# Low parts on GpSimd in the last batch, a second pair of probability buffers, and weight splits moved later in a fused perceiver layer

### What is the reference?

```python
def reference(x, ctx, w_q, w_kv, w_out, b_out, ...):
    # 1. cross attention, 16 heads of 64; ctx is 32 x 1601 x 192
    q = layernorm(x) @ w_q
    k, v = split(ctx @ w_kv, 2)
    attn = softmax(q_h @ k_h.T * 64 ** -0.5)
    x = x + (attn @ v_h, heads joined) @ w_out + b_out
    # 2. time mixing (RWKV): z = layernorm(x), shifted = z one token earlier
    k, v, r = (z * m + shifted * (1 - m)) @ W.T  for each of the three; r = sigmoid(r)
    # scan over tokens: num, den decay by exp(-exp(time_decay)), each token adds exp(k) * v, exp(k)
    x = x + (r * wkv) @ Wo.T + bo
    # 3. feed forward, width 1024
    x = x + relu(layernorm(x) @ w1 + b1) @ w2 + b2
    return x
```

### What was edited?

In the last batch GpSimd takes the low parts of the values' weights and of head 0, which VectorE took; ScalarE's splits of the weights and of head 0 stand behind its exponentials of the step, not ahead of them, and head 1 is split behind the loop. The four last probabilities alternate between two pairs of buffers: the new pair lies where the last batch's transposed context was, so its first use waits for the last scores. The four last products stand closer together in TensorE's list. The load of head 0 is issued later, the others take the raw buffers in turn (n % 3), and the loads, stores and splits behind the loop are put in a new order; the splits of the mixing weights are one or two heads later, and TensorE waits for them matrix by matrix.

```diff
@@ -457,7 +458,9 @@
         nat0 = put("nat0", [P, KT, 2 * DC], F32R)
         stage = put("stage", [P, 2, HQ])
         q_hi1, q_lo1 = put("q_hi1", [P, 2, HQ], F32R), put("q_lo1", [P, 2, HQ], F32R)
+        ct_hi1_at = put.at
         ct_hi1, ct_lo1 = put("ct_hi1", [P, 2, CW], F32R), put("ct_lo1", [P, CW], F32R)
+        nat1_at = put.at
         nat1 = put("nat1", [P, KT, 2 * DC], F32R)
         ct_hi, ct_lo, q_hi, q_lo, nat = (ct_hi0, ct_hi1), (ct_lo0, ct_lo1), (q_hi0, q_hi1), (q_lo0, q_lo1), (nat0, nat1)
         prob = put("prob", [P, PW])
@@ -469,6 +472,10 @@
         halfmax, negmax = put("halfmax", [P, 2, 2]), put("negmax", [P, 2])
         rowsum, rowtot, rinv = put("rowsum", [P, 2, 2]), put("rowtot", [P, 2]), put("rinv", [P, SB])
         assert put.at <= turned_at
+
+        put = placer(nc, ct_hi1_at, "p2_")
+        last_hi, last_lo = put("last_hi", [P, KT, G, R], F32R), put("last_lo", [P, KT, G, R], F32R)
+        assert put.at <= nat1_at
         raw = shared[:, 0:KT * DC].rearrange("p (t c) -> p t c", c=DC)
         o_t = shared[:, KT * DC:KT * DC + DC * SB].rearrange("p (k s x) -> p k s x", s=SB, x=R)
...
@@ -583,9 +590,9 @@
                 body(r, False, False)
             body(NB // SPB - 1, False, True)
-        def slot_of(n):
-
-            return (n - 1) % RAW if n > 0 else 0
+        def pt_of(p):
+
+            return (last_hi, last_lo) if p in (STEPS - 4, STEPS - 2) else (pt_hi, pt_lo)
         def two_tiles(c, half):
...
@@ -690,7 +695,6 @@
                         load_qk(n + 1, 1, stage[:, 1, :])
                     move(n * PPB, 0, begins)
                     if ends:
-                        load(0)
                         sp.wait_ge(nat_done, 2 * NB)
                         sp.dma_start(wo_raw, w_out.rearrange("(j p) n -> p j n", p=P)).then_inc(wo_in, 16)
                     if not ends:
@@ -704,6 +708,8 @@
                         load_ct_b(n + 1, 1, stage[:, 1, :])
                     if not begins:
                         store(n - 1, 1)
+                    if ends:
+                        load(0)
                     move(n * PPB + 2, 0, False)
                     if not ends:
                         if not begins:
@@ -717,28 +723,30 @@
             for h in range(2):
                 load_ct_a(1, h, stage[:, h, :])
             passes(sp, body)
-            for n in range(1, 5):
-                load(n)
+            load(1)
+            load(2)
             move(NB * PPB - 1, 1, False)
+            load(3)
             store(NB - 1, 0)
-            load(5)
             sp.wait_ge(wo_lo_done, 1)
             load_x(0)
+            load(4)
             load_x(1)
-            for n in range(6, 9):
-                load(n)
+            load(5)
+            load(6)
             store(NB - 1, 1)
             sp.dma_start(channel[:, :, :], channels).then_inc(ch_in, 16)
             sp.dma_start(b1_col[:, :], b1_cols).then_inc(ch_in, 16)
             for n, v in enumerate((b_out, bo, b2)):
                 sp.dma_start(bias[:, n, :], v.partition_broadcast(P)).then_inc(b_in, 16)
-            load(9)
+            load(7)
+            load(8)
             for half in stored:
                 sp.wait_ge(half, 16 * G * NB)
             for m in range(4):
                 sp.dma_start(square[:, m, :, :], squares[m, :, :].rearrange("(k p) n -> p k n", p=P)).then_inc(sq_in, 16)
-            for n in range(10, 17):
+            for n in range(9, 17):
                 load(n)
             sp.wait_ge(sq_lo_done, 13)
...
@@ -804,6 +812,26 @@
                 nc.gpsimd.tensor_tensor(x[:, t0:t1, DC:2 * DC], raw[:, t0:t1, :], bits(x[:, t0:t1, 0:DC]),
                                         ALU.subtract).then_inc(nat_done, 1)
+            def value_weights_lo_a():
+                pool.wait_ge(wv_zero, 6)
+                pool.wait_ge(wv_hi_done, 1)
+                nc.gpsimd.tensor_tensor(wva_lo[:, :, 0:3:2, :], wva_raw, bits(wva_hi[:, :, 0:3:2, :]), ALU.subtract).then_inc(wv_lo_done, 1)
+
+            def value_weights_lo_b():
+                for r in range(2):
+                    rows, cols_of = slice(r * DCB, (r + 1) * DCB), slice(r * DH, (r + 1) * DH)
+                    pool.wait_ge(wv_hi_done, 2 + r)
+                    pool.wait_ge(wv_lo_done, 1 + r)
+                    nc.gpsimd.tensor_tensor(wvb_lo[rows, :, cols_of], wvb_raw[rows], bits(wvb_hi[rows, :, cols_of]), ALU.subtract).then_inc(wv_lo_done, 1)
+                pool.wait_ge(wv_lo_done, 3)
+
+            def first_lo_a():
+                pool.wait_ge(o_hi_done, 1)
+                nc.gpsimd.tensor_tensor(oa_lo[0], oa[0], bits(oa_hi[0]), ALU.subtract)
+
+            def first_lo_b():
+                nc.gpsimd.tensor_tensor(ob_lo[0], ob[0], bits(ob_hi[0]), ALU.subtract).then_inc(o_lo_done, 1)
+
             def body(r, first, last):
                 for j in range(SPP):
                     u, n, par = j % SB, r * SPB + j // SB, j // SB
@@ -815,14 +843,26 @@
                         prepare_nat(n, 1, par)
                     if u == 5 and not ends:
                         prepare_nat(n + 1, 0, 1 - par)
+                    if ends and u == 3:
+                        value_weights_lo_a()
+                    if ends and u == 4:
+                        value_weights_lo_b()
+                    if ends and u == 6:
+                        first_lo_a()
+                    if ends and u == 7:
+                        first_lo_b()
+
+            def last_low(j, halves):
+                p = STEPS + j - LAG
+                hi_part, lo_part = pt_of(p)
+                for h, (t0, t1) in halves:
+                    pool.wait_ge(pt_hi_done, p * 2 + h + 1)
+                    nc.gpsimd.tensor_tensor(lo_part[:, t0:t1, :, :], by_tile(j, t0, t1), bits(hi_part[:, t0:t1, :, :]),
+                                            ALU.subtract).then_inc(pt_lo_done, 1)
             passes(pool, body)
-
-            for j in range(LAG):
-                p, (t0, t1) = STEPS + j - LAG, THALF[0]
-                pool.wait_ge(pt_hi_done, p * 2 + 1)
-                nc.gpsimd.tensor_tensor(pt_lo[:, t0:t1, :, :], by_tile(j % 4, t0, t1), bits(pt_hi[:, t0:t1, :, :]),
-                                        ALU.subtract).then_inc(pt_lo_done, 1)
+            halves = list(enumerate(THALF))
+            last_low(0, halves); last_low(1, halves); last_low(2, halves[:1]); last_low(3, halves[:1])
             pool.wait_ge(o_done, STEPS)
             identity(nc, pool, ident, ident_done)
             nc.gpsimd.memset(bits(xnT_hi[:, :, :, 0:1]), 0.0).then_inc(pads_zero, 1)
...
@@ -1041,6 +1081,21 @@
                 nc.scalar.activation(hid_hi[s], cols[n % 2][:, :], ACT.Relu, bias=b1_col[:, f:f + 1])
                 nc.scalar.activation(hid[s], cols[n % 2][:, :], ACT.Relu, bias=b1_col[:, f:f + 1]).then_inc(hid_done, 1)
+            def last_high(j):
+                p = STEPS + j - LAG
+                hi_part, _ = pt_of(p)
+                act.wait_ge(moved[j // 2], NB // SPB * (SPP // 4) * MOVES)
+                if j == 0:
+                    act.wait_ge(scores_ready, STEPS)
+                else:
+                    act.wait_ge(acc_ready, p - 1)
+                for t0, t1 in THALF:
+                    last = t1 == KT
+                    done = nc.scalar.activation(hi_part[:, t0:t1 - last, :, :], by_tile(j, t0, t1 - last), ACT.Copy)
+                    if last:
+                        done = nc.scalar.activation(hi_part[:, KT - 1:KT, :, :], by_tile(j, KT - 1, KT), ACT.Copy, scale=second[:, 0:1])
+                    done.then_inc(pt_hi_done, 1)
+
             def body(r, first, last):
                 for j in range(SPP):
                     u, n, par = j % SB, r * SPB + j // SB, j // SB
@@ -1052,15 +1107,15 @@
                         prepare_nat(n, 1, par, first and j < 2 * SB)
                     if u == 5 and not ends:
                         prepare_nat(n + 1, 0, 1 - par, begins)
+                    if ends and u == SB - 1:
+                        last_high(0)
+                    step(r, j, first)
                     if ends and u == 1:
                         value_weights()
                     if ends and u == 4:
+                        out_weights()
+                    if ends and u == 5:
                         o_hi(0)
-                    if ends and u == 5:
-                        out_weights()
-                    if ends and u == 7:
-                        o_hi(1)
-                    step(r, j, first)
             for h, (lo, hi) in enumerate(CHALF):
@@ -1077,13 +1132,10 @@
             def last_share(j):
                 drain(NB // SPB, j, False)
-            def last_high(j):
-                raise_high(NB // SPB, j, False)
-
-            last_share(0); last_high(0); at(0); last_share(1); at(1); o_hi(2); last_high(1); o_hi(3); at(2); last_share(2); last_high(2); at(3)
-            o_hi(4); last_share(3); o_hi(5); last_high(3); at(4); o_hi(6); last_share(4); at(5); o_hi(7); decays(); at(6); o_hi(8); mix_weights(KEY)
```

(84 more changed lines are left out.)

### What does the profiler show before the change?

How to read it: one execution, slowest core, us unless ns; L and a number is a source line. 1 busy time by engine, 2 the same in 40 slices (tenths; PEclk the granted TensorE clock), 3 DMA queues, 4 the chain that set the end, 5 groups by cost and what they waited for, 6 DMA issues and landing times.

```text
span 2410.7 us, 44070 instructions
## 1 busy us (share of the span) xinstructions
PE 2298.6 (95%) x13696; PEld 2103.1 (87%) x13696; DVE 1840.2 (76%) x3676; ACT 1546.6 (64%) x2690; POOL 1592.2 (66%) x792
## 2 busy tenths in 40 slices
PE   4968999999999999999999999999999998879999
PEld 3648989999999999999999999999999997768888
DVE  7767777777777777777777777777777777769884
ACT  4656666676767676767676767676766665455444
POOL 2006888888888888888888888888888885221111
PEclk9989999999999999999999999999999999989999
DMA  5867888888888888888888888888888886877000
GB/s 154 241 198 172 191 196 196 204 200 201 199 199 199 199 198 201 200 202 201 201 200 199 199 200 200 199 198 199 198 199 199 196 194 147 189 182 181 14 10 27
DMA packets 384511, 438.94 MB, mean 182 GB/s; under 512 B 81600, under 2 KB 355392, under 8 KB 384448
## 3 DMA queue, kind: packets, MB, share of 16 engines
q1 hardware_dynamic: 384448, 438.14, 76.9%
HBM read 167.42 MB, written 52.43 MB: 91 GB/s over the span
## 4 chain that ended last, share of the span: by engine, by line
PE 38%; POOL 28%; issue 17%; DVE 5%; SPq 4%; ACT 1%; DMA 1%; POOLq 0%; ACTq 0%; DVEq 0%
POOL p_pt_lo L777 15%; PE p_scores L1399 14%; PE p_acc L1418 9%; POOL p_nat L804 4%; PE p_acc L1420 4%; POOL p_q_lo L789 4%; SPq L633 3%; POOL p_ct_lo L785 3%; POOL p_ct_hi L796 3%; PE p_cols L1449 2%; PE p_scores L1506 2%; PE p_scores L1550 2%; PE p_cols L1537 2%; PE p_scores L1465 1%; PE p_acc L1422 1%
## 5 line engine op out<-in xcount | busy, mean ns | idle before, releaser
L777 POOL TENSOR_TENSOR p_pt_lo<-p_landed,p_pt_hi 128x768 fp32r<-128x768 f32 x504 | 992.9, 1991 | 336.3 <-ACT p_pt_hi L887 336.3
L1418 PE MATMUL p_acc<-p_nat,p_pt_hi 128*128 128x384 f32 x3072 | 900.1, 360 | 7.9 <-POOL p_pt_lo L777 6.9
L1420 PE MATMUL p_acc<-p_nat,p_pt_lo 128*128 128x192 f32 x3072 | 770.3, 251 | 0.0
L1399 PE MATMUL p_scores<-p_ct_hi,p_q_hi 128*128 128x512 f32 (+2 forms) x2048 | 706.0, 348 | 35.0 <-ACT p_prob L923 21.1
L923 ACT ACTIVATE p_prob<-p_scores,p_negmax 128x800 f32<-128x800 f32 (+1 forms) x512 | 471.4, 926 | 400.6 <-DVE p_negmax L1137 400.2
L1399 PE MATMUL p_scores<-p_ct_hi,p_q_lo 128*128 128x512 f32 (+2 forms) x2048 | 705.4, 348 | 0.0
L1418 PEld LDWEIGHTS p_acc<-p_nat,p_pt_hi 128*128 128x128 f32 x3072 | 576.5, 188 | 14.9 <-POOL p_pt_lo L777 8.1
L1420 PEld LDWEIGHTS p_acc<-p_nat,p_pt_lo 128*128 128x128 f32 x3072 | 586.1, 191 | 0.1
L887 ACT ACTIVATE p_pt_hi<-p_landed 128x768 fp32r<-128x768 f32 x512 | 404.9, 838 | 164.2 <-PE p_acc L1422 127.3
L1399 PEld LDWEIGHTS p_scores<-p_ct_hi,p_q_hi 128*128 128x128 f32 x2048 | 390.2, 191 | 81.6 <-ACT p_prob L923 22.9
L1145 DVE STREAM_TRANSPOSE turned<-p_prob 128x1536 f32<-128x1536 f32 x256 | 452.7, 1768 | 0.0
(11 more groups left out here) (208 smaller groups left out, 3071.4 us busy)
## 6 DMA issues: line engine op xcount, KB each, us to landing
p_landed<-turned SPq DMA_DIRECT2D x2048, 104.0 KB, 2.3
resid<-in_ctx SPq DMA_DIRECT2D x128, 288.0 KB, 5.0
o_scratch<-resid SPq DMA_DIRECT2D x256, 96.0 KB, 2.7
qk_scratch<-p_out_a SPq DMA_DIRECT2D x16, 1024.0 KB, 4.6
p_raw<-o_scratch SPq DMA_DIRECT2D x32, 512.0 KB, 4.8
p_stage<-qk_scratch SPq DMA_DIRECT2D x31, 512.0 KB, 3.8
p_stage<-qk_scratch SPq DMA_DIRECT2D x62, 256.0 KB, 4.2
p_stage<-in_ctxT SPq DMA_DIRECT2D x31, 401.0 KB, 4.7
```

The lines of the kernel that those rows point to most:

```text
L777: nc.gpsimd.tensor_tensor(pt_lo[:, t0:t1, :, :], by_tile(slot, t0, t1), bits(pt_hi[:, t0:t1, :, :]), ALU.subtract).then_inc(pt_lo_done, 1)
L1399: last = nc.tensor.matmul(scores[:, S0 + lo:S0 + hi], w, x, start=m == 0, stop=m == len(terms) - 1)
L1418: nc.tensor.matmul(acc[k % 2][:, 0:2 * DC], pt_hi[:, t, :, :].rearrange("p i x -> p (i x)"), x[:, t, :], start=t == 0, stop=False, skip_gr ...
L1420: nc.tensor.matmul(acc[k % 2][:, 0:DC], pt_lo[:, t, :, :].rearrange("p i x -> p (i x)"), x[:, t, 0:DC], start=False, stop=False, skip_grou ...
```

### How long did it take before?

| what | value |
|---|---|
| time, median of 3 | 2416.43 us (2416.27 to 2416.73) |
| the profiled execution | 2412.48 us, span 2410.7 us |
| busy share of the span | TensorE 95%, weight loads 87%, VectorE 76%, GpSimd 66%, ScalarE 64% |
| TensorE busy in 20 us, 1980 to 2000 us | 20.00, granted clock 1.00 |
| the same, 2000 to 2080 us | 13.93, 17.14, 17.91, 13.32; clock 0.83, 0.91, 1.00, 0.83 |
| the same, 2080 to 2160 us | 20.00, 15.35, 10.65, 18.51; clock 1.00, 0.91, 0.74, 1.00 |
| the same, 2160 to 2180 us | 20.00, clock 1.00 |
| scores of one step in the chain, from 1980.14, 2008.30, 2028.22, 2037.30 us | 3.69, 5.92, 5.47, 3.69 us |
| turned probabilities to landed | 16 issues of about 0.60 us each, 2.3 us from issue to landing |
| a head's rows, DRAM to raw buffer | 4.8 us from issue to landing (512 KB) |

### What was expected?

The prediction took TensorE, busy for 95% of the span, to set the time, with idle gaps in and just after the last batch. It summed 12 us ahead of the end of the scores and 11 us net behind: 2393 us, range 2384 to 2404.

### What happened to the run time?

Change in run time: -0.23%.

The change is worth a quarter of a per cent: 2410.3 us (median of 12 runs, 2407.63 to 2417.21) against 2416.35 us (12 runs), ratio 0.9977 with a 95% interval of 0.9967 to 0.9986. The profiled execution has a span of 2407.2 us. The forecast of 23 us less was nearly four times too much.

A forecast was written before the change was run, and what follows sets the result against it.

The forecast's parts named there:

- 3 us for all head loads together: Behind the scores: head loads 3.5 us apart, three buffers, sharing the DMA with x, biases and squares, give back some 3 us.
- Ahead of the last scores: 12 us forecast: Last batch up to its last scores: about 11 us idle and 3 us slow clock go, less about 2 us delay.
- the gap behind the value weights (6.08 us): Last batch: TensorE's 6.08 us gap goes once ScalarE splits the values' weights behind its exponentials, not ahead of them.
- the one behind VectorE's low parts (2.26 us): Between two steps of the last batch: TensorE's 2.26 us gap goes as GpSimd takes the low parts.
- the 3 us of slow clock: Scores behind the last batch's gaps: 5.92 and 5.47 us where 3.69 is usual, so 3 us saved.
- the first term: The 12 us counted as saved ahead of the end of the last batch's scores.
- delay the next high part by 2 us: Last batch: ScalarE's split of the values' weights, now behind the exponentials, delays the next high part by about 2 us.
- Behind the last scores: 11 us net forecast: Behind the scores: 16 us of gaps and some 4 us slow clock go, about 6 and some 3 us given back.
- ScalarE's 10.82 us wait ahead of the mixing weights: Behind the scores: this wait goes, as the squares' transfer starts earlier and their splits stand two heads later.
- 6.68 us gap ahead of the first heads: Behind the scores: the 6.68 us before the first value product goes, since the first head's low part is ready.
- the 6 us forecast: Third last product waits for the last step's turn, 16 issues of 0.6 us and 2.3 us to land: about 6 us lost.
- The way to a slower kernel that the forecast named: Sync queue holds the last probabilities' moves behind head 0's load, waiting for GpSimd; loads starve TensorE: 2424 us, slower 0.03.

### Why was the prediction wrong?

The direction was right, and the places where the old kernel idled were right. The size was not: 23 us forecast, 6 us measured (2416.35 to 2410.3 us; 7.3 us in the two traces between the start of the last batch and a value product late in the heads). The main cause is that the change set up two new waits of ScalarE for head loads, 7.29 us and 6.48 us long, which became TensorE gaps of 6.46 and 7.17 us. The forecast had nothing for the first, and 3 us for all head loads together. These two are not the whole of what was missing: with head 0 split one step later and head 7 loaded earlier the kernel took 2406.6 us, still 14 us over the forecast of 2393 us, as other waits stood close behind both.

**Ahead of the last scores: 12 us forecast, 0.4 us measured.** The forecast took away the gap behind the value weights (6.08 us) and the one behind VectorE's low parts (2.26 us). Both went, as said. TensorE's idle time between the batch's first and last scores was 10.99 us before (6.08, 0.59, 2.26, 0.62, 1.44), and is 10.92 us after (0.19, 0.87, 2.84, 0.56, 6.46). The step that failed is that nothing new would wait. The load of head 0 was moved in the sync engine's list from ahead of sixteen transfers of turned probabilities and a store to behind them, and issued at 2040.04 us; ScalarE came to head 0 at 2039.26 us, 7.29 us before it was there, with the next step's high part behind it. The product behind the gap then ran mostly at the lower of TensorE's two clocks, 1.2 GHz: the granted clock from 2050 to 2058 us is 0.59, and the product's 25 matmuls took 6.45 us, against 3.8 us at full clock. So the 3 us of slow clock that the forecast took off here (the two step times that it names give 4.0 us) came back too: without the gaps, this stretch has 59.5 us of matmuls, and had 59.8 us. With head 0 split one step later and nothing else changed, the gap was gone, this stretch was 6.9 us shorter and the kernel took 2405.9 us. So this one place took more than half of the first term.

By the Trainium skill, "DMA: Bandwidth & Descriptors", Rules for kernel authors, a transfer is to be issued early, and its semaphore waited on late. The case agrees: head 0 was issued late and waited on at once, and moving only the wait by a step gave 4.4 us by the medians, 2.8 us in the traces. Issuing it early had its price here: at its old place the load would have waited until GpSimd had ended the weights' low parts, at 2032.8 us, and the sixteen transfers behind it, which began at 2026.8 us, with it. No run tried that.

**The price of ScalarE's own work in a step.** The forecast said that the split of the value weights would delay the next high part by 2 us. It did: that split ran from 2008.53 us on, the high part began at 2010.78 us, and TensorE idled 2.84 us. With the split put back ahead of the exponentials the kernel took 2413.3 us, 3 us more than the change. Net of its own gap, this order gained 3 us, half of the old 6.08 us gap. The other parts of the change, GpSimd's low parts and the second pair of buffers, were not put back alone, so what each of them is worth is not shown.

**Behind the last scores: 11 us net forecast, 6.9 us measured.** The four last products close together did what was said of them: from the last scores to the end of the last product it is 30.9 us, and was 45.0 us. The squares came early enough, and ScalarE's 10.82 us wait ahead of the mixing weights is gone. It was not the later splits that did this: with the splits at their old places ScalarE waited 1.48 us there, and the kernel took 2405.3 us. That leaves the earlier last products: counted from the start of the last batch, the store of the last result, which stands ahead of the squares in the queue, was issued at 107.4 us in place of 117.1 us. The 6.68 us gap ahead of the first heads is gone too, and the wait for the last step's turned probabilities cost TensorE 2.67 us, not the 6 us forecast.

What failed is the step on the heads' loads, priced at 3 us. TensorE's idle time from the last scores to the late head was 24.2 us, of which the forecast named 16.2 us, and is 20.1 us (1.41, 2.67, 0.38, 0.95, 7.17, 1.18, 0.36, 3.95, 2.02); the other 2.8 us gained are time of the matmuls, whose granted clock was 0.92 and 0.94 ahead of and behind the last product, and is 1.00 and 0.96. The gap at head 7 alone is 7.17 us. Head 7's buffer was free at 2093.9 us; its load was issued at 2102.3 us, behind a store that waited for the last result, and the channels and biases. Its transfers then took 6.1 and 6.9 us to land, where the forecast counted 4.8 us. The forecast had looked at spacing and bandwidth, and not at what stood ahead of each load in the one in-order list. Moving that load alone ahead of the store moved the wait to the next head (0.58 us at head 7, 4.42 us at head 8) and gave no time, 2412.3 us. With head 0 split later and head 7 loaded earlier, loading only an eighth of the squares' bytes left the gap at head 8 as it was (3.77 against 3.81 us). So order in the queue set the gap at head 7; what sets the one that took its place is not settled, but the squares' bytes do not.

**Gains don't pass through whole.** Once the wait for head 0 was gone, 3.8 us of its 6.9 us came back up to the end of the last product: ScalarE waited 3.05 us for probabilities that hadn't landed, with the last exponentials behind them, and the third of the last products began 3.0 us later behind the last scores. The next limit, the transfers of the turned probabilities, was that near. The way to a slower kernel that the forecast named is near to what took the gain, and not the same: head 0's load was to wait for GpSimd and hold the probabilities' transfers behind it. In the trace it was issued 7.3 us after GpSimd's low parts were ready and held nothing up; what waited was ScalarE's list.

### What carries over to other kernels?

When a load is moved later in an in-order list, look for every engine that waits on it and for what stands behind that wait: a split that waits 7 us in a list takes the next step's critical operation with it. Where a gap is taken away, forecast at most the distance to the next wait, and add up when each load can start, transfer by transfer in the issuing engine's list, and not by bandwidth alone. Compare stretches between marks when the part ahead of the change varies by more than the change is worth.

### What did the runs show of the hardware?

The last batch begins at 1987.3 to 1996.3 us in eight profiles, though what runs ahead of it is the same program in all of them; from the late head to the end they agree within 0.6 us. So single profiles can't be compared by their span here, and medians can differ by some us that no edit explains.

The same low parts of two 64x512 blocks took VectorE 3.30 us in the last batch of the kernel before, one of them 2.58 us and the other 0.69 us, while GpSimd was in two subtractions of its own, which took it 4.89 us in place of 3.9 us and ended at 2023.7 us, 0.6 us before the first block's; GpSimd took 2.73 us for both blocks. By the Trainium skill, "Trainium Architecture — The Big Picture", What this means for kernel authors, VectorE and GpSimd contend for a shared port pair under an exclusive lock; the 2.58 us beside 0.69 us, and the 4.89 us beside 3.9 us, agree with that, though no run here took GpSimd's work away.

Four loads of 256 KB held the sync engine for 4.80 us and four of 32 KB with as many rows for 4.62 us, where the three loads of head 8 just ahead took 1.75 us. In the kernel before, the four of 256 KB took 3.24 us, so the hold is not fixed by their shape alone.
